# Normalizing the rows of two graph-attention layers on VectorE instead of GpSimd, with the pieces of all engines in a new order

## The edit

`normal` moves from GpSimd's list to VectorE's: the same subtraction and multiplication on the same 128 x 128 tiles. It no longer waits for layer 2 of the graph ahead before it writes XC, and `key_signs` gets a wait of its own. `root` stays on GpSimd. The order of the pieces in every engine's list is new, and the point at which a graph goes over from ahead to middle and from middle to behind is another: the list of ahead now runs from layer 0 to the first tile of layer 1, that of middle from there to the start of layer 3, and that of behind holds the rest of layer 3 alone.

```diff
-            def normal(l, b, i):                              (GpSimd)
-                s, dst = s01[l], (XB, XC)[l]
-                if l == 1 and i == 0:
-                    at_least(pool, s23[2].x_done, T * b)
-                pool.wait_ge(s.rstd_ready, T * b + i + 1)
-                pool.sem_inc(wait_taken, 1)
-                pool.tensor_scalar(dst[:, i, :], Z[:, i, :], mv[:, i, 0:1], rstd[:, i:i + 1],
-                                   ALU.subtract, ALU.mult).then_inc(s.x_done, 1)
...
+            def normal(l, b, i):                              (VectorE)
+                s, dst = s01[l], (XB, XC)[l]
+                dve.wait_ge(s.rstd_ready, T * b + i + 1)
+                dve.tensor_scalar(dst[:, i, :], Z[:, i, :], mv[:, i, 0:1], rstd[:, i:i + 1],
+                                  ALU.subtract, ALU.mult).then_inc(s.x_done, 1)
...
             def key_signs(L, b):
...
+                dve.wait_ge(s.xp_done, 3 * b + 3)
...
             def together(ahead, middle, behind):              (VectorE, its end)
...
+                if ahead:
+                    finish(0, ahead[0], 6)
+                    pt_copy(0, ahead[0], 7)
+                if middle:
+                    projected(L3, middle[0], 0)
+                if ahead:
+                    normal(0, ahead[0], 2)
+                    normal(0, ahead[0], 3)
+                    normal(0, ahead[0], 4)
+                    normal(0, ahead[0], 5)
+                    finish(0, ahead[0], 7)
+                if middle:
+                    projected(L3, middle[0], 1)
+                    projected(L3, middle[0], 2)
+                    key_max(L3, middle[0])
+                    key_signs(L3, middle[0])
+                if ahead:
+                    normal(0, ahead[0], 6)
+                if middle:
+                    key_top(L3, middle[0])
+                if ahead:
+                    normal(0, ahead[0], 7)
```

More of the change, by code:

```diff
@@ L468, in together @@
                 if middle:
+                    copy_mask(middle[0])
                     load_query(L2, middle[0], 0)
+                if ahead:
+                    load_edges(*ahead, 5)
+                if middle:
                     load_query(L2, middle[0], 1)
@@ L472, in together @@
                 if ahead:
-                    load_edges(*ahead, 5)
+                    load_edges(*ahead, 6)
                 if middle:
@@ L476, in together @@
                 if ahead:
-                    load_edges(*ahead, 6)
+                    load_edges(*ahead, 7)
+                if middle:
+                    restore_blocks(middle[0])
+                    load_query(L3, middle[0], 0)
                 if behind:
                     store(*behind)
-                if ahead:
-                    load_edges(*ahead, 7)
             def in_turn(k):
@@ L598, in together @@
             def together(ahead, middle, behind):
[L600 to L604, removed]
-                if middle:
[L606 to L619, removed]
+                if middle:
+                    root(1, middle[0], 0)
+                    root(1, middle[0], 1)
+                    root(1, middle[0], 2)
@@ L635, in together @@
-                if behind:
-                    combine(L3, behind[0], 4)
                 if middle:
                     root(1, middle[0], 3)
-                    normal(1, middle[0], 2)
                 if behind:
+                    combine(L3, behind[0], 3)
+                    combine(L3, behind[0], 4)
                     combine(L3, behind[0], 5)
+                if middle:
+                    root(1, middle[0], 4)
+                if behind:
                     combine(L3, behind[0], 6)
@@ L643, in together @@
                 if middle:
-                    normal(1, middle[0], 3)
-                    root(1, middle[0], 4)
-                    normal(1, middle[0], 4)
                     root(1, middle[0], 5)
                     root(1, middle[0], 6)
-                    normal(1, middle[0], 5)
-                    normal(1, middle[0], 6)
                     root(1, middle[0], 7)
-                    normal(1, middle[0], 7)
+                if ahead:
+                    root(0, ahead[0], 0)
                 if behind:
@@ L954, in together @@
                 if ahead:
-                    square(*ahead, 0)
+                    lift(0, *ahead, 0)
+                if behind:
+                    below_zero(behind[0], 0)
+                if ahead:
+                    expo(0, *ahead, 0)
+                if behind:
+                    below_zero(behind[0], 1)
                 if middle:
@@ L958, in together @@
                 if ahead:
-                    lift(0, *ahead, 0)
-                    square(*ahead, 1)
-                    square(*ahead, 2)
-                    expo(0, *ahead, 0)
                     lift(0, *ahead, 1)
@@ L966, in together @@
                 if ahead:
+                    pt_copy(0, ahead[0], 0)
+                    square(*ahead, 1)
+                    expo(0, *ahead, 1)
+                    lift(0, *ahead, 2)
+                    square(*ahead, 2)
                     square(*ahead, 3)
-                    expo(0, *ahead, 1)
-                    pt_copy(0, ahead[0], 0)
-                    lift(0, *ahead, 2)
                     pt_copy(0, ahead[0], 1)
+                    expo(0, *ahead, 2)
                 if middle:
+                    query_rows(L2, middle[0])
                     exponentials(L2, middle[0])
-                    query_rows(L2, middle[0])
                 if ahead:
-                    expo(0, *ahead, 2)
+                    lift(0, *ahead, 3)
                 if middle:
@@ L979, in together @@
                 if ahead:
-                    lift(0, *ahead, 3)
+                    expo(0, *ahead, 3)
+                    pt_copy(0, ahead[0], 2)
                 if middle:
@@ L983, in together @@
                 if ahead:
-                    pt_copy(0, ahead[0], 2)
-                    square(*ahead, 4)
-                    expo(0, *ahead, 3)
+                    lift(0, *ahead, 4)
                 if middle:
@@ L991, in together @@
                     cast(L2, middle[0], 1, 0)
+                if ahead:
+                    pt_copy(0, ahead[0], 3)
+                if middle:
                     steps(L2, *middle, 1, 0)
@@ L994, in together @@
                 if ahead:
-                    lift(0, *ahead, 4)
+                    expo(0, *ahead, 4)
                 if middle:
                     steps(L2, *middle, 2, 0)
-                if ahead:
-                    pt_copy(0, ahead[0], 3)
-                    square(*ahead, 5)
-                if middle:
                     steps(L2, *middle, 2, 1)
                 if ahead:
-                    expo(0, *ahead, 4)
                     lift(0, *ahead, 5)
+                    square(*ahead, 4)
+                    square(*ahead, 5)
+                    pt_copy(0, ahead[0], 4)
                 if middle:
@@ L1009, in together @@
                 if ahead:
-                    pt_copy(0, ahead[0], 4)
+                    expo(0, *ahead, 5)
+                    lift(0, *ahead, 6)
+                    pt_copy(0, ahead[0], 5)
+                    expo(0, *ahead, 6)
+                    lift(0, *ahead, 7)
+                    pt_copy(0, ahead[0], 6)
+                    square(*ahead, 6)
+                    expo(0, *ahead, 7)
+                if middle:
+                    xtb(L3, middle[0], 0)
+                if ahead:
+                    pt_copy(0, ahead[0], 7)
+                if middle:
+                    xtb(L3, middle[0], 1)
+                if ahead:
+                    square(*ahead, 7)
+                    edges(ahead[0], 0)
+                    xt(1, ahead[0], 0)
+                    xt(1, ahead[0], 1)
+                if middle:
+                    exponentials(L3, middle[0])
+                    query_rows(L3, middle[0])
+                    cast(L3, middle[0], 0, 1)
+                if ahead:
+                    lift(1, *ahead, 0)
+                if middle:
+                    cast(L3, middle[0], 0, 0)
+                    cast(L3, middle[0], 1, 1)
+                if ahead:
+                    expo(1, *ahead, 0)
+                if middle:
+                    cast(L3, middle[0], 1, 0)
+                if ahead:
+                    lift(1, *ahead, 1)
+                if middle:
+                    steps(L3, *middle, 0, 0)
+                if ahead:
+                    pt_copy(1, ahead[0], 0)
             def in_turn(k):
@@ L1527, in together @@
                 if behind:
+                    cut(L3, behind[0], 0, 1)
+                    mask_sums(L3, behind[0], 0)
+                    own_steps(L3, *behind, 1)
+                    cut(L3, behind[0], 1, 2)
+                if middle:
+                    row_max(1, *middle, 2)
+                if behind:
+                    cut(L3, behind[0], 1, 0)
+                if middle:
+                    pt_copy(1, middle[0], 1)
```

(225 more changed lines are left out.)

438 lines of the change are left out of this document (114 added, 324 removed).

## The program it belongs to

```python
def _layernorm(x, axis=-1, eps=1e-05):
    m = jnp.mean(x, axis=axis, keepdims=True)
    v = jnp.var(x, axis=axis, keepdims=True)
    return (x - m) / jnp.sqrt(v + eps)

# layers 0 and 1: e = leaky_relu of (a_k * hidden) @ hidden^T, picked by adj, softmax, times hidden
# layers 2 and 3: additive attention with 4 and 8 heads, masked by adj, softmax, times projected rows
x = _layernorm(x + _L0_gnn_ref(x, adj, L0_gnn_a), axis=-1)
x = _layernorm(x + _L1_gnn_ref(x, adj, L1_gnn_a_0, L1_gnn_a_1, L1_gnn_a_2, L1_gnn_a_3), axis=-1)
x = _layernorm(x + _L2_gnn_ref(x, adj, L2_gnn_W, L2_gnn_b, L2_gnn_att_src, L2_gnn_att_dst), axis=-1)
x = _layernorm(x + _L3_gnn_ref(x, adj, adj, L3_gnn_W, L3_gnn_a), axis=-1)
```

## Baseline

| what | before |
|---|---|
| time, median of 3 runs | 1640.38 us |
| the profiled execution: its time | 1640.37 us |
| the profiled execution: its span | 1638.4 us |
| TensorE matmul busy | 1410.8 us (86%) |
| VectorE busy | 1263.6 us (77%) |
| ScalarE busy | 1125.9 us (69%) |
| GpSimd busy | 611.7 us (37%) |
| mean granted TensorE clock | 0.946 |

### Its profile

How to read it: one execution, slowest core, us unless ns; L and a number is a source line. 1 busy time by engine, 2 the same in 40 slices (tenths; PEclk the granted TensorE clock), 3 DMA queues, 4 the chain that set the end, 5 groups by cost and what they waited for, 6 DMA issues and landing times. The chain is left out here.

```text
span 1638.4 us, 46338 instructions
## 1 busy us (share of the span) xinstructions
PE 1410.8 (86%) x18300; PEld 1183.0 (72%) x18300; DVE 1263.6 (77%) x2669; ACT 1125.9 (69%) x1409; POOL 611.7 (37%) x766
## 2 busy tenths in 40 slices
PE   3979989999899888998899988999889998997672
PEld 1646968878687777877688776878768686886572
DVE  1535879988799677995789867998679977896696
ACT  2657759875797737985588746987369774884382
POOL 0312340653336431553406523173333645063205
PEclk9999999999999998998899988999989999998797
DMA  3012124130522105131150304213042212202040
GB/s 107 14 65 84 49 50 122 39 106 3 120 53 99 47 18 129 28 116 30 35 138 17 121 10 102 71 40 104 4 120 53 80 65 56 53 2 91 14 96 15
DMA packets 53793, 105.04 MB, mean 64 GB/s; under 512 B 15554, under 2 KB 32067, under 8 KB 52547
## 3 DMA queue, kind: packets, MB, share of 16 engines
q1 hardware_dynamic: 53570, 101.93, 22.2%
HBM read 37.95 MB, written 4.19 MB: 26 GB/s over the span
## 5 line engine op out<-in xcount | busy, mean ns | idle before, releaser
L825 ACT ACTIVATE arena<-Q,kbig 128x1024 fp8e4<-128x1024 f32 x480 | 514.2, 1139 | 52.7 <-PE op L2026 43.0
L1910 PE MATMUL sp<-xT,aT 128*128 128x512 f32 x512 | 252.5, 616 | 22.1 <-DVE nmax L1164 15.9
L1374 DVE TENSOR_TENSOR arena<-arena,mask 128x768 int32<-128x768 int32 (+1 forms) x288 | 254.5, 903 | 20.7 <-issue 11.2
L745 ACT ACTIVATE arena<-sp 128x1024 f32<-128x1024 f32 x128 | 130.3, 1018 | 196.0 <-PE sp L1915 196.0
L2026 PE MATMUL op<-PCf,arena 128*128 128x66 bf16 x6144 | 215.6, 199 | 36.4 <-issue 19.0
L2026 PEld LDWEIGHTS op<-PCf,arena 128*128 128x128 fp8e4 x6144 | 212.7, 101 | 40.8 <-issue 40.4
L592 POOL TENSOR_TENSOR MVf<-MVf,RSf 128x136 f32<-128x136 f32 (+1 forms) x80 | 56.7, 709 | 476.3 <-DVE MVf L1336 444.6
L2000 PE MATMUL pj<-PCf,mask 128*128 128x136 bf16 (+1 forms) x3072 | 219.2, 236 | 14.6 <-DMA mask<-maskN 7.1
L2000 PEld LDWEIGHTS pj<-PCf,mask 128*128 128x128 fp8e4 x3072 | 213.2, 102 | 21.8 <-issue 18.0
L2021 PE MATMUL op<-PCf,arena 128*128 128x102 bf16 x4096 | 202.6, 208 | 13.7 <-DVE arena L1374 10.8
L1164 DVE CUSTOM_DVE_ANT_0 arena<-sp,arena 128x1024 f32<-128x1024 f32 x128 | 156.4, 1222 | 72.5 <-ACT arena L745 68.7
(11 more groups left out here) (132 smaller groups left out, 2085.6 us busy)
## 6 DMA issues: line engine op xcount, KB each, us to landing
Q<-QR SPq DMA_DIRECT2D x96, 512.0 KB, 5.0
adj_in<-in_adj_dram SPq DMA_DIRECT2D x64, 512.0 KB, 6.0
mask<-maskN SPq DMA_DIRECT2D x8, 1024.0 KB, 5.3
XA<-in_x_dram SPq DMA_DIRECT2D x8, 512.0 KB, 5.0
out_dram<-y_out SPq DMA_DIRECT2D x8, 512.0 KB, 4.6
mask<-maskN SPq DMA_DIRECT2D x8, 128.0 KB, 4.4
att<-in_L_gnn_a_dram SPq DMA_DIRECT2D x16, 0.1 KB, 1.5
a<-in_L_gnn_a_dram SPq DMA_DIRECT2D x8, 0.5 KB
```

What stands on the lines that cost most here:

```text
L745: act.activation(E[i % 2], SP, ACT.Relu, scale=SLOPE - 1.0).then_inc(s.lift_done, 1)
L825: act.activation(G[:, h % 2, j, :], Q[n % NQ][:, :], ACT.Relu, scale=STEEP, bias=kbig[:, j, h:h + 1], saturate=False).then_inc(s.relu_done, 1)
L1374: dve.tensor_tensor(G_bits[:, h % 2, words], G_bits[:, h % 2, words], mask_bits[:, words], ALU.bitwise_and).then_inc(s.g_ready, 1)
L1910: pe.matmul(SP[:, n * HALF:(n + 1) * HALF], aT[:, 128 * i:128 * i + 128], xT[:, n * HALF:(n + 1) * HALF], start=True, stop=False)
```

## A guess before measuring

The prediction took TensorE to bound the loop, with small gaps. Of 57.9 us of waits for GpSimd's rows it counted 32 us coming back, 1640 - 32 = 1608 us, with a range of 1572 to 1645 us.

## Timing with the edit

Change in run time: -4.2%.

The changed kernel takes 1573.01 us (median of 4 runs, 1568.29 to 1574.52) against 1641.0 us before (median of 4 runs of the old kernel): a ratio of 0.9581 (95% interval 0.956 to 0.9603), 68 us less. The profiled execution took 1572.95 us, its span is 1571.2 us.

The account below looks back on a forecast made before the run.

Parts of the forecast that it names:

- What bounds the kernel: In the loop TensorE bounds the kernel with small gaps: matmuls busy 90% of a 185 us stretch, about 19 us gaps.
- No term for the new order: The new order of pieces could add to the gain or take from it; it was given no size.
- The term of the move: TensorE's waits for both layers' rows from GpSimd, 57.9 us in all; 32 us of them were to come back.
- GpSimd's 1958 ns per tile: Normalizing one tile takes GpSimd 1958 ns or 1136 ns; VectorE does the same operation and shape in 339 ns.
- VectorE's added 43.4 us: 128 normalized tiles added to VectorE, 5.4 us per graph; share about 83%, below TensorE's, so most should hide.
- The way to a slower kernel: VectorE stands still for roots, delaying TensorE; added work lies half on the path: about 1662 us; chance of slower 0.18.
- Fill and drain: Before and after the steady loop: little change, as the whole way of one graph stays as long.

## Review

### Why the prediction was right in direction, but short in size and wrong on the cause

The main cause of the measured 68 us is the new order of the pieces, and not the engine that normalizes the rows: with the new order and the rows normalized on GpSimd as before, the kernel took 1569.4 us, 0.9581 of before (0.9561 to 0.9602), the same ratio as the whole change. The forecast of 32 us less was booked on the move of that work alone, and the move is worth nothing here; that its sign came out right is luck.

- **What bounds the kernel.** The prediction had TensorE as the limit, with small gaps, and that was the right reading. The time per graph fell from 189.9 to 179.7 us, TensorE's gaps in five graphs from 92.0 to 61.2 us, and its matmul time there from 857.8 to 837.4 us.
- **No term for the new order, "since the trace has no price for it".** This is the step that failed: the whole gain stands in this term. For one part of it the trace did have a price. In six graphs VectorE waited for an edge tile whose load stood in the queue behind the output's store, 23.1 us in all, and TensorE's gaps behind these waits were 16.1 us. With only that load and that store exchanged in the old order, the kernel took 1613.4 us, 26 us less.
- **The term of the move: 32 us back out of 57.9 us of waits for GpSimd.** It was a term for the rows of both layers, and in the old order it held for one of them: with layer 0's rows moved to VectorE alone the kernel took 1605.2 us, 34 us less, but with both layers' rows 1632.0 us, 7 us less. For this change it failed, because the same diff reorders TensorE's list and VectorE's. The premise was that TensorE had nothing else to take while it waited. That is a property of the old list. In the new one, projections of layer 3 stand between layer 0's last weighted product and layer 1's transposes. With the rows on GpSimd TensorE's wait for layer 0's rows is then 1.8 us; with the transposes put back directly behind the product it is 14.3 us again, and the kernel takes 1586.5 us instead of 1569.4.
- **GpSimd's 1958 ns per tile taken as its price, against 339 ns on VectorE.** It was the price of that place. In the trace of before one tile took 3.04 us at 416.8 us, while VectorE ran subtractions and multiplications of 128x1088 and 128x1024 from two tensors, and the same instruction took 0.80 us at 404.1 us in the new order, while VectorE copied one of TensorE's products and then stood idle; 0.80 us is also its median there. The Trainium skill's GPSIMD Engine Reference, Specifications, says that GpSimd's SBUF interfaces are shared with VectorE and contended by VectorE's instructions with two SBUF inputs or in a two-port mode; the trace agrees with it, 3.04 against 0.80 us.
- **The two stalls together.** With the load ahead of the store and layer 0's rows on VectorE, the old order took 1585.3 us: 54 of the 68 us. The remaining 14 us were not taken apart. TensorE still waits 20.6 us for layer 0's rows in that kernel and 0.9 us in the changed one, but this alone doesn't explain them: with layer 0's rows on VectorE, the old load order and layer 3's mask products put in the place of that wait, it fell to 0.9 us too, but other waits came for it, and the kernel took 1606.5 us, against 1605.2 us without the mask products there. The order's two cures without any move, the load first and the transposes later, were not run together.
- **What came with the gaps.** The prediction counted the gaps alone. The granted clock rose from 0.95 to 0.98 in the steady part. TensorE's clock has two levels, 1.2 and 2.4 GHz, and the low one came behind its gaps: in the trace of before a stretch of 40 us with 6.7 us of waits for layer 0's rows had a mean grant of 0.91, and the 50 us before and after it 1.00. The 72 mask products right behind such waits took 7.23 us before, and the same products 4.88 us in the changed kernel. In five graphs the matmul time fell by 20 of 51 us; in the trace of the new order with GpSimd's rows, where no matmul record is missing, by 17 of 55 us. That the clock is the whole of it is read from the traces and was not tested apart.
- **VectorE's added 43.4 us, most of it expected to hide.** The size was right, as the 128 instructions took 0.34 us each in the median; VectorE's busy time rose by only 26.4 us, which was not taken apart. As forecast, it is not what bounds the kernel: with these instructions on GpSimd the time is the same.
- **The way to a slower kernel, VectorE standing still for the roots.** It did not come in the new order, where VectorE waits 4.1 us for them. In the old one, with both layers' rows moved, VectorE waited 16.7 us for roots, against 6.0 us with layer 0's rows alone, and the kernel was 27 us slower than with those alone. That the roots are the cause of these 27 us is not shown.
- **Fill and drain.** They changed by 3.7 and 0.6 us, as forecast.

### What to carry to other kernels

When a wait stands in a static list, ask first which other ready piece could stand there, and only then which engine could end it sooner; here both cured the same stall, and their gains did not add (34 and 23 us apart, 33 us together). Follow each gap of the bounding engine back over every queue: here a load that was ready to go stood behind a store that was not, and exchanging the two gave 26 us. A diff that moves work and reorders it at once needs a price for each of the two.

### What the hardware showed that I had not expected

GpSimd's time for one instruction changed with what VectorE did beside it. In the trace of before, four output tiles in a row took 3.14 us at 516.7 us, where VectorE's larger operations read TensorE's products (ptp, pj and op), and 7.88 us at 538.3 us, where VectorE was running large operations on two tensors, none of them such a product.

The loop's jump back costs some microseconds each time, in both orders. After the change it is VectorE that stands still longest there, and TensorE behind it:

```profile
604.75 0.96 DVE L1338 TENSOR_TENSOR arena<-arena,mask 128x768 int32<-128x768 int32 x1 [7.09 <-issue]
605.62 1.22 DVE L1121 CUSTOM_DVE_ANT_0 arena<-sp,arena 128x1024 f32<-128x1024 f32 x1
```
```profile
607.04 3.42 PE L1913 MATMUL sp<-xT,aT 128*128 128x512 f32 x4 [6.09 <-DVE nmax L1121]
```

VectorE waits 7.09 us for nothing that the profile shows, at the point where its list begins anew, and TensorE then waits 6.09 us for the row maximum. Before, TensorE's own gap there was 3.93 us. The four 512-column score matmuls that follow took 3.42 us after the change, at a mean grant of 0.63 in the 4 us from 607 us, against 1.98 us at 591.1 us in the same graph, where the grant was 1.00.
